# A fused two-layer model on one core: the ninth key chunk of the attention denominators, added by VectorE instead of multiplied by TensorE

**Profiler page.** One profiled execution on the slowest core, in us unless ns is written; L12 is line 12 of the kernel. 1 busy time (PEld: TensorE's weight loads), 2 busy tenths in 40 slices (PEclk: granted clock), 3 DMA queues, 4 the chain that ended last, 5 costly groups with the idle time before them and its releaser, 6 DMA issues. The chain is left out here.

```text
span 1260.1 us, 18247 instructions
## 1 busy us (share of the span) xinstructions
PE 994.3 (79%) x5374; PEld 780.0 (62%) x5374; DVE 734.0 (58%) x1779; ACT 558.2 (44%) x862; POOL 518.7 (41%) x416
## 2 busy tenths in 40 slices
PE   6959958983576794999999999621416999999996
PEld 2537746662344563777777777521415999999996
DVE  1556874655798333777777777486854334444431
ACT  1337972213676233566666665100104443555441
POOL 7020005431000115456556563352562766666673
PEclk9959988996898796999999999865557999999998
DMA  9306000000000018333543550002235344445422
GB/s 325 132 5 210 0 0 1 0 1 0 1 0 0 26 37 122 47 62 51 75 71 51 65 75 1 1 0 81 98 118 139 44 96 110 105 103 113 91 24 24
DMA packets 58059, 78.84 MB, mean 63 GB/s; under 512 B 9080, under 2 KB 50529, under 8 KB 55585
## 3 DMA queue, kind: packets, MB, share of 16 engines
q1 hardware_dynamic: 48482, 65.28, 22.4%
q0 software_dynamic: 9536, 13.07, 6.0%
HBM read 56.18 MB, written 22.14 MB: 62 GB/s over the span
## 5 line engine op out<-in xcount | busy, mean ns | idle before, releaser
L1254 PE MATMUL ps<-s_exp_and_cauchy,s_value_blocks 128*128 128x282 f32 x576 | 161.8, 419 | 3.3 <-issue 3.3
L1222 POOL TENSOR_TENSOR s_value_blocks<-s_values,s_head_sum 128x1024 f32<-128x1024 f32 x32 | 75.6, 2364 | 132.5 <-PE ps L1286 127.5
L1899 ACT ACTIVATE s_hidden<-ps 128x360 f32<-128x360 f32 x128 | 60.5, 473 | 138.6 <-PE ps L1760 137.0
L1254 PEld LDWEIGHTS ps<-s_exp_and_cauchy,s_value_blocks 128*128 128x128 f32 x576 | 104.3, 193 | 26.6 <-issue 3.9
L1797 POOL TENSOR_TENSOR s_hidden_low<-s_hidden,s_hidden_high 128x360 fp32r<-128x360 f32 x64 | 83.0, 1300 | 80.2 <-ACT s_hidden_high L1900 79.6
L1760 PE MATMUL ps<-s_w_high,s_hidden_low 128*120 128x256 f32 x384 | 107.7, 280 | 0.0
L1760 PE MATMUL ps<-s_w_low,s_hidden_high 128*120 128x256 f32 x384 | 107.5, 280 | 0.0
L1760 PE MATMUL ps<-s_w_high,s_hidden_high 128*120 128x256 f32 x384 | 107.4, 280 | 0.0
L1760 PE MATMUL ps<-s_xT_high,expert_w_high 128*128 128x360 f32 x256 | 90.4, 353 | 11.4 <-ACT s_hidden_high L1900 10.1
L1242 PE MATMUL ps<-qT,s_key_blocks 128*128 (+1 forms) x576 | 83.1, 301 | 9.8 <-POOL s_key_blocks L1213 9.8
L1242 PEld LDWEIGHTS ps<-qT,s_key_blocks 128*128 128x128 f32 x576 | 76.3, 201 | 21.7 <-issue 21.7
(11 more groups left out here) (291 smaller groups left out, 2417.5 us busy)
## 6 DMA issues: line engine op xcount, KB each, us to landing
s_values<-values SPq DMA_DIRECT2D x128, 128.0 KB, 4.0
expert_w<-in_w_dram SPq DMA_DIRECT2D x16, 1024.0 KB, 7.6
expert_rows<-empty_rows SPq DMA_DIRECT2D x8, 731.2 KB, 10.3
s_rows<-expert_rows SPq DMA_DIRECT2D x8, 731.2 KB, 6.1
patches<-in_patches_dram SPq DMA_DIRECT2D x2, 1536.0 KB, 13.2
values<-s_v SPq DMA_DIRECT2D x6, 384.0 KB, 2.5
out_dram<-H SPq DMA_DIRECT2D x6, 384.0 KB, 2.7
s_values<-values SPq DMA_DIRECT2D x128, 16.0 KB, 4.0
```

Source lines behind the costliest of these rows:

```text
L1222: nc.gpsimd.tensor_tensor(vb[:, n, 0:NKC - 1, :], v8[:, slot, 0:NKC - 1, cols], same_head, ALU.mult).then_inc(vb_ready, 1)
L1254: nc.tensor.matmul(o_pw, vb[:, n, j, :], pw[:, n, j, :], start=(j == 0), stop=(j == NKC - 1), skip_group_check=True)
L1899: nc.scalar.activation(hid[:, r % RING, :], ps[:, 2 + r % 2, 0:HC], ACT.Silu)
```

**Starting point.**

| what | value |
|---|---|
| median of 3 runs | 1259.75 us (1259.34 to 1262.33) |
| the profiled execution, own time | 1261.86 us |
| its span in the profile | 1260.1 us |
| TensorE busy in the span | 994.3 us (79%) |
| VectorE busy | 734.0 us (58%) |
| ScalarE busy | 558.2 us (44%) |
| GpSimd busy | 518.7 us (41%) |

**Task.**

```python
S = jnp.einsum('bhnd,bhmd->bhnm', Q, K) / dh ** 0.5      # 16 batches, 16 heads, 141 x 141
W_tau = jax.nn.softmax(S, axis=-1)
W_sigma = 1.0 / ((1.0 + jnp.abs(S) / b_) ** 2 + t_ ** 2)
W_sigma = W_sigma / W_sigma.sum(axis=-1, keepdims=True)
tau = jnp.einsum('bhnm,bhmd->bhnd', W_tau, V)
sigma = jnp.einsum('bhnm,bhmd->bhnd', W_sigma, V)
f = 0.5 * tau + 0.5 * sigma
```

**Modification.** VectorE first makes a column new_key of 128 zeros and ones, the maximum of each row of the second head matrix. In each step, once the eight chunks of both kinds are summed, it multiplies the ninth chunk (128 x 282, both kinds side by side) by that column and adds it to the sums. TensorE then has one product for each denominator, and waits on one semaphore in place of two.

```diff
+        new_key, new_key_ready = k.sb(c, "s7_new_key", [P, 1]), k.sem("s7_new_key")
+        summed = k.sem("s7_summed")
...
             def head_sums(i, p):
 
                 u, n = 4 * i + p, p % 2
-                pe.wait_ge(exp_summed, u + 1)
-                pe.wait_ge(cauchy_summed, u + 1)
+                pe.wait_ge(summed, u + 1)
                 for dst, cols in ((z_p, slice(0, L)), (z_w, slice(L, 2 * L))):
-                    nc.tensor.matmul(dst, hsum[:, 0, :], zs[:, n, cols], start=(dst is z_w), stop=False,
-                                     skip_group_check=True)
-                    last = nc.tensor.matmul(dst, hsum[:, 1, :], pw[:, n, NKC - 1, cols], start=False, stop=True,
+                    last = nc.tensor.matmul(dst, hsum[:, 0, :], zs[:, n, cols], start=(dst is z_w), stop=True,
                                             skip_group_check=True)
                 last.then_inc(sums, 1)
...
         def _(dve):
             at, bt = VEC["t"][0], VEC["beta"][0]
             nc.vector.sem_inc(parts, 3)
+            dve.wait_ge(const, 32)
+            nc.vector.tensor_reduce(new_key[:], hsum[:, 1, :], AX.X, ALU.max).then_inc(new_key_ready, 1)
+            dve.wait_ge(new_key_ready, 1)
...
                 if middle:
                     dve.wait_ge(cauchy, v + 2)
                     chunk_sums(v, m, 1).then_inc(cauchy_summed, 1)
+
+                    dve.wait_ge(exp_summed, v + 1)
+                    dve.wait_ge(cauchy_summed, v + 1)
+                    nc.vector.scalar_tensor_tensor(zs[:, m, :], pw[:, m, NKC - 1, :], new_key[:], zs[:, m, :], ALU.mult,
+                                                   ALU.add).then_inc(summed, 1)
```

**Outcome.** New time over old: 1.0129, so slower.

The changed kernel takes 1276.72 us (1276.02 to 1277.29, 4 runs) against 1259.85 us (4 runs) for the kernel before: the ratio is 1.0129, with a 95% interval of 1.0117 to 1.0141. It is 16.9 us slower.

What follows compares the result with a forecast made beforehand. The prediction took TensorE to set the pace in attention: 1259.75 us, less 15.4 us for the removed products, plus 0.5 us for one reduction, the added pass fitting VectorE's idle time, gives 1244.9 us; predicted 1245 us, range 1241 to 1252 us.

Steps and rivals of the forecast that it cites:

- TensorE sets the pace; the two products are worth 0.48 us a step, 15.4 us in all.: Attention, 32 steps: TensorE busy 79.97 of 80 us; removing two of four denominator products saves 0.48 us each step, 15.4 us.
- The added pass costs 0.45 us by the nearest row.: Attention, each step: one added VectorE pass over 128x282, priced at 0.45 us from a sum of that size.
- It goes where VectorE was idle for 1.01 us, and what spills over meets another 0.84 us.: Added pass and wait fill the 0.53 us left of VectorE's 1.01 us idle; spill meets 0.84 us before the next maxima.
- The denominators read sums made a whole step earlier, so TensorE does not wait for the pass.: Attention denominators: their sums come from a whole step earlier, so the added VectorE pass causes no TensorE wait.
- The strongest way to end on the other side: VectorE's outputs and maxima come late, 1263 us.: Attention: pass and wait delay VectorE beyond TensorE's 0.48 us gain; net 0.1 us per step, 1263 us; slower given 0.04.
- The small reduction at the start of the stage: One reduction at the start of the stage, estimated to add about 0.5 us once.

**Why the prediction was wrong.**

The main cause: VectorE's new pass over the ninth chunk, or the last chunk sum ahead of it, stands still while GpSimd builds the value blocks (the values spread over the heads, 2.4 us), in 30 of 32 steps of the changed kernel. The added pass takes 2.43 us in the median and 0.51 us when nothing is in its way. When the changed kernel was given one more wait, so that GpSimd built the values behind the pass, the time fell from 1276.72 to 1248.52 us with the same work on every engine. That wait is the whole difference between a loss of 1.3% and a gain of 1.0% on the kernel before.

The forecast was 1245 us, in a range of 1241 to 1252 us; the time was 1276.72 us. With the wait, at 1248.52 us, it is in the range, so it was the price of the added pass that failed and not the worth of the products.

- **"TensorE sets the pace; the two products are worth 0.48 us a step, 15.4 us in all."** Right as a price. With the products taken away and GpSimd's build kept behind the sums, the step went from 9.22 to 8.75 us and the time to 1242.68 us. But this was conditional on GpSimd: with the products taken away and nothing else changed, the time was 1256.87 us. The end of the denominators also starts GpSimd's value build. Started 0.48 us earlier, the build overtakes the last chunk sum, which had started only 0.19 us ahead of it, and holds it for 2.35 us in about every second step.
- **"The added pass costs 0.45 us by the nearest row."** The step that failed. The row was of a pass of the same size at a time when GpSimd did nothing; undisturbed, the added pass took 0.51 us, near that price. But it was put just behind the start of the 2.36 us build. There it takes 2.4 us, five times its price. The forecast listed TensorE, VectorE and ScalarE, and never asked what GpSimd was doing then, though GpSimd was busy for 46.49 of the 80 us between 560 and 640 us, and the trace of the kernel before has its build at 604.21 us, just where the pass would go.
- **"It goes where VectorE was idle for 1.01 us, and what spills over meets another 0.84 us."** The idle time was there, and 0.5 us would have fitted ahead of the maxima: with the build behind the pass, VectorE was again idle for 0.85 us there. A pass of 2.4 us does not fit. In one step of the changed kernel the maxima start 0.57 us after the end of the scores, and TensorE waits 0.89 us for VectorE to take the older outputs. The pass was still not free, as the forecast had it: with the build held back in both kernels, the step was 8.96 us with the pass and 8.75 us without it (0.2 us a step, 5.8 us in all), small beside the hold.
- **"The denominators read sums made a whole step earlier, so TensorE does not wait for the pass."** Right; TensorE's wait is for the outputs that VectorE takes behind the pass.
- **"The strongest way to end on the other side: VectorE's outputs and maxima come late, 1263 us."** This did come about, but the forecast had no cause for it; it was sized at a net 0.1 us a step and is 0.6 us (9.83 against 9.22 us), and an end on the slower side was given a chance of 4%.
- The small reduction at the start of the stage, put at 0.5 us from no row, took 0.285 us, and is of no account.

The two halves of the change don't add up. The products taken away alone gave -3.6 us, the pass added alone +11.3 us, together +7.7 us, and the change measured +16.9 us. Each half alone is held in 15 steps of 32, since a held step makes TensorE late, and with it the next build, and the next pass gets away. Together, the earlier denominators close this way out, and 30 steps are held. That the rest of the sum comes from this is read from these counts, and no run separates it further.

The Trainium skill has the rule that would have told, on the page "SBUF — State Buffer", section "SBUF: two separate sides": VectorE and GpSimd share a pair of ports that one instruction takes for itself for its whole length, and a VectorE instruction with two SBUF inputs needs it against a GpSimd instruction that reads SBUF; whichever starts first has it. The traces agree: the chunk sum that starts 0.19 us ahead of the build takes 0.30 us, and the one that starts 0.28 us behind takes 2.35 us. At the edge the records don't decide: with the pass added alone, it is recorded as starting up to 0.02 us ahead of the build in 7 steps, and is held there all the same (2.7 us).

That GpSimd's build does not stop every VectorE pass can be read from the kernel before. There the three passes that take the older outputs run beside the value build in 30 of 32 steps. Each reads one operand from PSUM (where TensorE's results are, ps in the rows) and one from SBUF (the tiles that begin with s_):

```profile
604.21 2.36 POOL L1222 TENSOR_TENSOR s_value_blocks<-s_values,s_head_sum 128x1024 f32<-128x1024 f32 x1 [4.00 <-PE ps L1286]
...
605.34 0.31 DVE L1397 SCALAR_TENSOR_TENSOR ps<-ps,s_inv_sums 128x141 f32<-128x141 f32 x1 [1.01 <-ACT s_inv_sums L1339]
...
606.02 0.30 DVE L1402 TENSOR_TENSOR fT<-ps,s_cauchy_part 128x141 f32 x1 [0.17 <-DVE s_cauchy_part L1399]
```

None of these 90 passes took over 0.32 us. The last chunk sum is the same operation as the last of them and as large (128x141), but reads both operands from SBUF; started during a build, it took 2.35 to 2.48 us. The held passes are all of that kind. What stays open: the operands of one pass were never changed by themselves, and a pass with one SBUF operand and none in PSUM was not looked at.

**What to carry to other kernels.**

Price a VectorE pass with two operands in SBUF not by its size but by where it starts: put GpSimd's row of the timeline beside it, and if a GpSimd instruction on SBUF is running then, the price is the rest of that instruction. When a change makes an engine's result earlier, list everything that this result releases, on engines off the critical path too; here the first to profit was a GpSimd build that had room to wait, and it took the place of a pass that had none. If the two collide, one wait that keeps the engine with spare time behind the other may be worth as much as the work that was removed, or more: here it gave 28 us in the changed kernel and 14 us with the products taken away alone, and the products were worth 15 us.

**What the runs showed of the hardware.**

- A held VectorE pass shows no idle time: it is recorded as busy from its normal start to a little after the end of GpSimd's instruction (0.31 us for the added pass, as 611.23 against 610.92 us; 0.16 us for the shorter chunk sum). VectorE's busy time rose by 73.5 us, of which 32 undisturbed passes of 0.51 us would have made 16 us. The sign of a hold is the spread within one line (511 to 2565 ns) and not the busy share.
- The sign stood in the trace of the kernel before, outside the steady loop: the first halving of a chunk sum (128x564) took 722 to 739 ns in 62 of 64 cases, but 914 and 1475 ns in two, both beside a GpSimd build.
- It acts in the other direction too. With the pass added alone, a value build that started 0.14 us after the pass took 2.6 us in place of 2.36 us. With the build held back behind the pass, GpSimd's later key build met a chunk sum: both records start at 606.25 us, the build of the last key chunk took 1.04 us (0.41 to 0.47 us in all but one of 31 records of the changed kernel), the sum its usual 0.72 us, and the sum behind it 0.59 us in place of 0.45 us:

```profile
606.25 1.04 POOL L1215 TENSOR_TENSOR s_key_blocks<-kT,s_head_sum 128x128 f32<-128x128 f32 x1
606.25 0.72 DVE L1366 TENSOR_TENSOR s_chunk_halves<-s_exp_and_cauchy 128x564 f32<-128x564 f32 x1
...
607.01 0.59 DVE L1368 TENSOR_TENSOR s_chunk_halves<-s_chunk_halves 128x282 f32<-128x282 f32 x1
```

- The hold can alternate between steps. A mean duration of 800 ns (all chunk sums, products taken away alone) or 1474 ns (the pass added alone) was in truth a mix of passes at 0.3 or 0.5 us and passes at 2.4 to 2.7 us.
